# One gather of the last tile moves from GpSimd to SyncE, row by row

## What was changed

The gather of the last tile (tile 3) and last gathered slot (19) is left out on GpSimd. SyncE loads the 128 row numbers into `singly_ids_sb` (one partition), and, once its other loads are issued, reads them 16 at a time into registers and issues a transfer of 512 bytes for each row. TensorE waits for all 128 of them before the last chunk.

```diff
+SINGLY_TILE = 3
+SINGLY_STEP = 16
...
+        singly_ids_sb = sb("singly_ids_sb", [1, P], I32)
...
+        singly_ids_landed = sem("singly_ids_landed")
+        singly_landed = sem("singly_landed")
...
+        def singly(t, f):
+
+            return t == SINGLY_TILE and f == FIRST_HOT - 1
+
...
                 load_table(i)
+            sp.dma_start(singly_ids_sb[:], singly_ids).then_inc(singly_ids_landed, 16)
             sp.dma_start(second_sb[:], second).then_inc(second_landed, 16)
...
             sp.dma_start(b2_sb[:], b2).then_inc(biases_landed, 16)
+            sp.wait_ge(singly_ids_landed, 16)
+            numbers = [sp.alloc_register(f"row_number_{i}") for i in range(SINGLY_STEP)]
+            source = gathered_tables[GATHERED - 1]
+            for first in range(0, P, SINGLY_STEP):
+                sp.load(numbers, singly_ids_sb[0:1, first:first + SINGLY_STEP])
+                for i in range(SINGLY_STEP):
+                    number = sp.snap(numbers[i], min_val=0, max_val=source.shape[0] - 1)
+                    sp.dma_start(rows[first + i:first + i + 1, SINGLY_TILE, FIRST_HOT - 1, :],
+                                 source[bass.ds(number, 1), :]).then_inc(singly_landed, 16)
             sp.wait_ge(y_dve, TILES)
...
                     for f in chunk_slots(c):
-                        if f != DENSE:
+                        if f != DENSE and not singly(t, f):
                             pool.indirect_dma_start(
...
-                pe.wait_ge(rows_landed[t][c], 16 * len([f for f in s if f != DENSE]))
+                pe.wait_ge(rows_landed[t][c], 16 * len([f for f in s if f != DENSE and not singly(t, f)]))
+                if singly(t, s[-1]):
+                    pe.wait_ge(singly_landed, 16 * P)
...
+        "singly_ids": ids[SINGLY_TILE * P:(SINGLY_TILE + 1) * P, gathered[-1]].reshape(1, P),
```

More of the change, by code:

```diff
@@ L109, in slot_tables, with build @@
     return [f for f in range(TABLES) if f not in hot], hot
-def build(nc, r_dense_x, ids, hot_ids, codes, second, gathered_tables, hot_tables, w1_pairs, w1_dense, w2, w3, b1, b2, out):
+def build(nc, r_dense_x, ids, singly_ids, hot_ids, codes, second, gathered_tables, hot_tables, w1_pairs, w1_dense, w2, w3, b1, b2, out):
     with ExitStack() as ctx:
@@ L624 @@
     out = nc.dram_tensor("out_dram", (1, BATCH), F32, kind="ExternalOutput").ap()
-    build(nc, aps["r_dense_x_dram"], aps["ids_dram"], aps["hot_ids_dram"], aps["codes_dram"], aps["second_dram"],
+    build(nc, aps["r_dense_x_dram"], aps["ids_dram"], aps["singly_ids_dram"], aps["hot_ids_dram"], aps["codes_dram"], aps["second_dram"],
           [aps[f"tbl_{f}_dram"] for f in gathered], [aps[f"tbl_{f}_dram"] for f in hot],
```

## The computation

```python
e = jnp.stack([tbl_0[ids[:, 0]], tbl_1[ids[:, 1]], ..., tbl_25[ids[:, 25]]], axis=1)   # 512 x 26 x 128
combined = jnp.concatenate([e, r_dense_x[:, None, :]], axis=1)                          # 512 x 27 x 128
interact = jnp.einsum('bfd,bgd->bfg', combined, combined)
z = interact[:, _TRIU_I, _TRIU_J]                      # 351 pairs
h = jnp.concatenate([z, r_dense_x], axis=1)            # 512 x 479
h = jnp.maximum(h @ W_top1 + b_top1, 0.0)              # 512 wide
h = jnp.maximum(h @ W_top2 + b_top2, 0.0)              # 256 wide
y = h @ W_top3
```

## The kernel as it stood

| | before |
|---|---|
| time, median of 3 runs | 125.46 us (124.69 to 125.51) |
| span of the profiled execution | 123.7 us |
| PE busy | 107.5 us (87%) |
| PEld busy | 95.2 us (77%) |
| DVE busy | 81.2 us (66%) |
| ACT busy | 78.1 us (63%) |
| POOL busy | 77.1 us (62%) |
| gathers of GpSimd (L286) | 76, 988 ns mean |
| gather, start to landing | 2.5 us median |
| SyncE queue idle before the store of the output | 90.2 us |

### Its profile

The page is one execution under the profiler, slowest core; times in us unless marked ns, Lnnn a source line. Parts: engine busy times, 40 slices in busy tenths (PEclk is TensorE's granted clock), DMA queues, the critical chain, the costliest instruction groups (busy, mean ns, idle before and its releaser), DMA issues.

```text
span 123.7 us, 2085 instructions
## 1 busy us (share of the span) xinstructions
PE 107.5 (87%) x724; PEld 95.2 (77%) x724; DVE 81.2 (66%) x198; ACT 78.1 (63%) x197; POOL 77.1 (62%) x83
## 2 busy tenths in 40 slices
PE   6979999959999995739999979999939998787993
PEld 6938878838877884729998969998929996787790
DVE  6499999999884289683207997309995112899411
ACT  4499999989992489470137994328990141898031
POOL 6888787887787878787878777777878750000000
PEclk9999999999999999995899999999996799999999
DMA  2986547357992212121212121121112120000000
GB/s 49 296 176 208 156 114 209 111 145 209 368 323 54 66 42 70 44 62 44 64 42 68 44 58 48 53 58 50 56 42 66 42 72 0 0 0 0 5 0 1
DMA packets 5731, 10.88 MB, mean 88 GB/s; under 512 B 2341, under 2 KB 3365, under 8 KB 5592
## 3 DMA queue, kind: packets, MB, share of 16 engines
q1 hardware_dynamic: 3274, 5.74, 15.7%
q0 software_dynamic: 2432, 4.99, 15.3%
q10 hardware_dynamic: 14, 0.01, 0.1%
HBM read 10.73 MB, written 0.00 MB: 87 GB/s over the span
## 4 chain that ended last, share of the span: by engine, by line
POOL 61%; issue 19%; DVE 7%; PE 7%; DMA 2%; POOLq 1%; ACT 0%; DVEq 0%
POOL rows L286 59%; DVE z L224 7%; DMA rows<-tbl_dram,ids_sb 2%; PE ps_m L398 2%; PE ps_g L381 2%; PE ps_m L425 1%; PE ps_g L398 1%; POOL xt L280 1%; POOLq L113 1%; PE ps_m L328 1%; DVE z L455 1%; PE ps_t L342 0%; ACT h L579 0%; DVE y L460 0%; POOL ident L278 0%
## 5 line engine op out<-in xcount | busy, mean ns | idle before, releaser
L286 POOL DMA_INDIRECT rows<-tbl_dram,ids_sb x76 | 75.1, 988 | 23.0 <-issue 23.0
L224 DVE COPY z<-ps_g 32x56 f32<-32x56 f32 x128 | 32.4, 253 | 13.2 <-PE ps_g L381 11.5
L224 ACT COPY z<-ps_g 32x56 f32<-32x56 f32 (+1 forms) x128 | 32.6, 255 | 9.9 <-PE ps_g L381 8.2
L381 PE MATMUL ps_g<-xt 128*123 128x112 f32 x256 | 30.4, 274 | 1.7 <-DVE z L224 1.4
L381 PEld LDWEIGHTS ps_g<-xt 128*123 128x123 f32 x256 | 28.6, 188 | 3.3 <-DVE z L224 2.0
L478 DVE TENSOR_TENSOR onehot<-ps_g,codes_sb 125x1024 fp32r<-125x1024 f32 (+1 forms) x14 | 20.1, 1479 | 1.7 <-PE ps_g L302 1.7
L342 PE MATMUL ps_t<-ident,rows 128*128 128x128 f32 x80 | 12.7, 278 | 9.2 <-DMA rows<-tbl_dram,ids_sb 9.2
L342 PEld LDWEIGHTS ps_t<-ident,rows 128*128 128x128 f32 x80 | 9.3, 142 | 11.7 <-DMA rows<-tbl_dram,ids_sb 10.9
L320 PE MATMUL ps_m<-onehot,hi 125*128 125x512 f32 x56 | 15.2, 411 | 0.9 <-ACT hi L532 0.9
L547 ACT ACTIVATE distance<-ps_g,codes_sb 125x512 f32<-125x512 f32 x21 | 13.1, 714 | 1.9 <-PE ps_g L302 1.8
L320 PE MATMUL ps_m<-onehot,lo 125*128 125x512 f32 x56 | 13.9, 391 | 0.0
(11 more groups left out here) (36 smaller groups left out, 85.5 us busy)
## 6 DMA issues: line engine op xcount, KB each, us to landing
table<-tbl_dram SPq DMA_DIRECT2D x7, 448.0 KB
rows<-tbl_dram,ids_sb POOLq DMA_INDIRECT x76, 2.5
w1p_sb<-w_pairs_dram SPq DMA_DIRECT2D x1, 1024.0 KB, 6.7
w_sb<-w_dram SPq DMA_DIRECT2D x1, 512.0 KB, 7.7
table<-tbl_dram SPq DMA_DIRECT2D x7, 52.0 KB
rows<-r_dense_x_dram SPq DMA_DIRECT2D x1, 256.0 KB, 5.5
w1d_sb<-w_dense_dram SPq DMA_DIRECT2D x1, 256.0 KB, 4.2
ids_sb<-ids_dram SPq DMA_DIRECT2D x1, 38.0 KB, 1.8
```

Source lines behind the costliest of these rows:

```text
L224: last = copy(dst, src)
L286: pool.indirect_dma_start(out=rows[:, t, f, :], out_offset=None, in_=gathered_tables[f - 1], in_offset=bass.IndirectOffsetOnAxis(ap=ids_sb ...
L381: last = pe.matmul(ps_g[0:GRAM_ROWS, n % 2, g // GPB, at:at + GROUP * COLS], vectors[:, b * ROWS:b * ROWS + GRAM_ROWS], xt[:, b:b + GROUP, ...
```

## A guess before measuring

TensorE's wait for the last rows, then a fixed chain of about 21 us, sets the end: 125.46 - 0.51 = 124.95 us. Predicted 125.0 us, between 124.2 and 136 us 8 times in 10.

## Measured

Change in run time: -0.56%.

The changed kernel took 124.66 us against 125.31 us before (medians of 20 runs each). The ratio of the time after to the time before is 0.9944, with a 95% interval of 0.9929 to 0.9959: 0.70 us less (0.51 to 0.89). In a second series, of 13 runs against 23, it was 0.9919 (0.9888 to 0.9949). Six of the changed kernel's 20 runs took 126.3 to 126.7 us, at a granted clock of 0.945 to 0.959 where most others have 0.972, and one of the 20 before took 126.8 us; the ratios leave out the runs marked as slow, which in the later series are not all that are so long.

What follows compares the result with a forecast made beforehand.

Steps and rivals of the forecast that it cites:

- The step that only idle time counts: Ahead of the last chunk's transposes: of 1.25 us saved, at most TensorE's 0.51 us of idle time reaches the end.
- TensorE as the one thing behind the last gather: Before the last transposes TensorE is busy until 102.03 us with layer 2 and the chunk before, untouched by the change.
- SyncE in time by little: SyncE's 128 fetches: free from about 32 us, about 0.5 us a row, ending near 98 us, needed by 102.0 us.
- The other side, 134 us at 0.6 us a row: Fetches land near 111 us, TensorE waits some 8.5 us longer before the last chunk; chance of over 1% slower 0.41.

## Looking back

### Why the prediction was right, and its gain too small

The forecast was no change beyond 1%, 125.0 us with a gain of 0.51 us at most; measured were 124.66 us and a gain of 0.70 us (0.51 to 0.89).

**Main cause.** The kernel gained 0.7 us of the 1.25 us that one gather costs GpSimd, because only the wait in front of the last chunk could shrink. In the profiles of the kernels before and after, layer 3 of tile 2 followed on the last transposes' start by 1.26 us, with 0.51 us of idle time in it, and by 0.53 us without any: 0.73 us. Behind that TensorE's own work, layer 2 of the tile before, is due. With two gathers replaced by plain transfers, and in a second profile of the changed kernel, TensorE again went from layer 2 straight into the last transposes.

The missing half microsecond was not lost to SyncE: with all 76 gathers kept and the 128 fetches added beside them the ratio was 0.9967 (0.9929 to 1.0005). Where the same gather was replaced by a plain transfer, with no single fetches, the ratio was 0.9913 (0.9879 to 0.9947), and the changed kernel's 0.9944 and 0.9919 in two series agree with it. The plain transfer's interval also holds the full 1.25 us (0.990), so that TensorE's own work is the limit rests on the profiles and not on that time.

**The step that only idle time counts** was right, but its size was too small. The prediction let at most 0.51 us through, the idle time that the row showed. Two pairs of transposes apart also take 0.22 us more than four in a row, and 0.73 us is what the profile after shows. Nor was 0.51 us a fixed figure: with all gathers in place and the fetches added beside them, the wait was 0.94 us, since TensorE arrived sooner when layer 1 of tile 2 ran at full granted clock (1.00 at 94 to 96 us against 0.50). Executions differ in this, so it is in part luck that the 0.73 us of one pair of profiles comes so close to the measured 0.70 us.

**TensorE as the one thing behind the last gather** was incomplete. With slot 19 brought by one plain transfer TensorE was free at 101.07 us in the profiled execution and still waited 0.85 us, for slot 17: that gather landed 4.31 us after its start at 97.58 us, where most take 2.5 us. With 32 more fetches in front it waited 0.48 us for the same slot, which took 3.94 us. In the profile of the kernel before, slot 17 landed at 101.4 us and slot 18 at 101.5 us (98.71 + 2.8), so with slot 19 gone at most 1.0 us could have come through even with TensorE waiting. In each of the eight profiles a packet of instructions of about 17 KB is on the DMA engines beside a gather that lands late. That this packet holds the gather up is argued from the coincidence in time; it was not moved to test it.

The Trainium skill, DMA: Bandwidth & Descriptors, in "Issuing engines are not separate DMA queues", says that DMAs of all issuing engines run on the same 16 DMA engines and interleave. It says in Runtime: NRT & Kernel Launch, "Instruction fetch mechanics", that instructions are fetched over DMA in blocks of 16 KiB at a cost that is mostly hidden. The page of the changed kernel counts 6 packets with 0.10 MB on queue q8, about 17 KB each, which agrees; as for the cost, a gather in flight beside one landed 0.8 to 1.8 us late in each profile, a coincidence in time and not a tested cause.

**One gather less ahead of the longest wait.** With slot 11's gather replaced instead, which sits ahead of a wait of 2.16 us, the products of tile 3 began at 102.13 instead of 103.50 us, so in that profile the full 1.25 us came through. The times don't bear it out: they fell in two groups, around 124.2 and 125.7 us, and the ratio was 0.9948 (0.9897 to 0.9999), no better than with the last gather replaced.

**SyncE in time by little** was right: estimated were 0.5 us a row and an end near 98 us; the rows took 0.51 us, the last was issued at 97.1 us and landed near 98.5 us. Two parts were off and cancelled: a landing takes at most 1.2 us after the issue, not 2, and the first fetch began at 33.9, not 32 us.

**The other side, 134 us at 0.6 us a row,** was the right mechanism, and too cheap. With 32 fetches added in front, 16.3 us of SyncE's time, TensorE waited 13.15 us and the kernel took 141.21 us, in the one run that there is. 3.0 us came after the wait: 1.25 us from a granted clock of 0.50 right behind the idle time, which the prediction left out, and most of the rest from a second fall of the clock 13 us later that also occurs without late rows. Whether a wait of 8.5 us would have brought the clock down as far was not run.

### What to carry to other kernels

Before shortening a list of transfers, look at what else is due when its last entry lands: the consumer's own work and the entry before it. What came through here is the idle time in front of the consumer, plus what it gains by running through, and it differs from one execution to the next with the granted clock. Rows fetched one by one from a free queue cost the others nothing measurable here (128 of them, ratio 0.9967, at most 1.0005), but at about 0.5 us each they have a deadline, and past it every row costs its full price, with some time at a lower TensorE clock besides (1.25 us here). Whether one gather taken off ahead of the longest wait is worth more than one off the end stayed open: a profile says so, the times don't.

### What the runs showed of the hardware

- A fetch with an address from a register takes SyncE 0.51 us all told: 225 ns for the transfer's instruction, 73 ns for two register instructions, 77 ns as its share of a load of 16 numbers (1.23 us), and 0.13 us in between. The Trainium skill's Runtime: NRT & Kernel Launch, "Instruction fetch mechanics", states about 200 ns for each register of such a load and speaks of the loads ahead of a kernel; in this load from a one-partition buffer it was 77 ns.
- The hardware queue q1 carried 3,532 packets after and 3,274 before: 258 more for 128 fetches and one load, or two packets for each row of 512 bytes.
- A single row landed at most 1.2 us after its instruction, a gather of 128 rows 2.5 us after its start.
- After 13 us with no work on TensorE the granted clock was 0.50, and the first 16 products of tile 3 took 3.21 us in the chain that ended last, where the changed kernel's took 1.96 us.
- The granted clock fell to about half in every profile between 74 and 98 us, but not at the same layer. Before and after the change it was 0.50 at 94 to 96 us, behind idle times of 2.16 and 2.11 us. With the fetches added to the kernel before, it was 0.50 at 76 to 78 us and 1.00 at 94 to 96 us, behind an idle time of 0.56 us.
- The median gather landed 2.5 us after its start. Of those from 93 us on, one in each profile took 3.3 to 4.3 us, in flight beside an instruction packet of about 17 KB (queue q8); gathers beside one of the smaller packets of queue q14 alone took 2.4 to 3.4 us.
